# A fused eight-layer kernel: state-space layer transposed with a cross block, its projections and convolution in a new order, the experts' 64-row products made adjacent, the first transform moved ahead

## What was changed

- State-space layer. The result is computed transposed (channels on the partitions): the decayed scores become the moving operand, x the weights with 64 columns, and two heads of a pair write to partitions 0 to 63 and 64 to 127. The state is gone; in its place a third 128 x 128 block for each head (the cross block) takes the first block's positions to the second's, with the scores of both. The transposes of y and their evacuations are gone; the sums of squares are products of TensorE with a column of ones; D is added from the convolved x by one operation for each half.
- Projections: products of the first chunk start after two of the four transposes, half of the gate's products are placed between the second and the third chunk, and the gate is computed transposed.
- Convolution: VectorE does 9 of 12 units, five ahead of the loop, one just before its first product and three in it. For the B and C channels of chunks 1 to 3, ScalarE scales the four taps from PSUM and GpSimd adds them. The silu of chunks 2 and 3 stands in the middle of the loop.
- Experts: the tail's second product uses 64 rows without padding; the two halves of slots lie in different halves of the rows, and their products are next to each other. Two more weight transfers for each expert.
- Third layer: its 64-row products alternate between the two halves of the rows.
- Fifth layer: the first transform stands ahead of the third and fourth transposes.

```diff
                 for dst, src in [(ew13[e % 2][:, 0:EXP_HID], I["L1_ffn_w1"][e]),
                                  (ew13[e % 2][:, EXP_HID:EXP_HID + TAIL], I["L1_ffn_w3"][e][:, FULL:EXP_HID]),
-                                 (ew13[e % 2][:, EXP_HID + TAIL:2 * EXP_HID], I["L1_ffn_w3"][e][:, 0:FULL]),
+                                 (ew13[e % 2][:, EXP_HID + TAIL:W13 - FULL], I["L1_ffn_w1"][e][:, FULL:EXP_HID]),
+                                 (ew13[e % 2][:, W13 - FULL:W13], I["L1_ffn_w3"][e][:, 0:FULL]),
                                  (ew2[e % 2][:, 0:NFB - 1], w2[0:FULL, :].rearrange("(j p) m -> p j m", p=P)),
+                                 (ew2[e % 2][0:TAIL, NFB - 1, :], w2[FULL:EXP_HID, :]),
                                  (ew2[e % 2][P - TAIL:P, NFB - 1, :], w2[FULL:EXP_HID, :])]:
...
+            def bc_conv(c):
+
+                pool.wait_ge(s_tap, c)
+                acc = xc[:, 2, CHUNK * c:CHUNK * (c + 1)].rearrange("p (b t) -> p b t", b=2)
+                for j in range(1, 4):
+                    src = tap2[(c - 1) % 2][:, j - 1, :].rearrange("p (b t) -> p b t", b=2)
+                    ins = g.tensor_tensor(acc[:, :, j:SEQ], acc[:, :, j:SEQ], src[:, :, 0:SEQ - j], ALU.add)
+                    if j < 3:
+                        link(ins)
+                ins.then_inc(s_convb, 1)
...
             pool.wait_ge(s_dexp, 1)
             decayed_x(0)
+            pool.wait_ge(s_sz, 2 * NC)
             for b in range(BATCH):
                 if b + 2 < BATCH:
                     decay_matrices(b + 2)
-
-                pool.wait_ge(s_yi, b + 1)
-                pool.wait_ge(s_xs, b + 1)
-                second = xdd[:, b % 2, 1]
-                g.tensor_tensor(second, second, yst[:, b % 2], ALU.add).then_inc(s_yd2, 1)
-                if b == 7:
-                    ln_rstd(6, 1)
                 if b + 1 < BATCH:
                     decayed_x(b + 1)
-
+                if b == 0:
+                    bc_conv(3)
+                t = slice(SEQ * b, SEQ * (b + 1))
                 pool.wait_ge(s_yd, b + 1)
-                pool.wait_ge(s_sz, 2 * NC)
-                g.tensor_tensor(ygt[:, b % 2], ygt[:, b % 2], sz[:, 2 * b:2 * b + 2, :], ALU.mult).then_inc(s_yg, 1)
+                g.tensor_tensor(ygT[:, :, t], ygT[:, :, t], szT[:, :, t], ALU.mult).then_inc(s_yg, 1)
...
+            def x_raw_out(c, k):
+                act.wait_ge(s_xbc, 3 * c + k + 1)
+                dst = xraw[:, k, CHUNK * c:CHUNK * (c + 1)] if k < 2 else bcraw
+                a.activation(dst, ps[:, 4 + k, :], ACT.Copy).then_inc(s_raw, 1)
+
+            def bc_taps_out(c):
+                act.wait_ge(s_xbc, 3 * c + 3)
+                if c >= 3:
+                    act.wait_ge(s_convb, c - 2)
+                a.activation(xc[:, 2, CHUNK * c:CHUNK * (c + 1)], ps[:, 6, :], ACT.Identity,
+                             bias=cols[:, 5:6], scale=cols[:, 17:18])
+                for j in range(1, 4):
+                    ins = a.activation(tap2[(c - 1) % 2][:, j - 1, :], ps[:, 6, :], ACT.Copy, scale=cols[:, 17 - j:18 - j])
+                ins.then_inc(s_tap, 1)
...
+            def bc_silu(c):
...
+            def z_out(n):
+                c, k = divmod(n, 2)
+                act.wait_ge(s_z, n + 1)
+                a.activation(szT[:, k, CHUNK * c:CHUNK * (c + 1)], ps[:, n % 4, :], ACT.Silu).then_inc(s_sz, 1)
+
+            ln_apply(5, 0)
+            ln_apply(5, 1)
+            xT_out(6, 0)
+            ln_apply(5, 2)
+            xT_out(6, 1)
+            x_raw_out(0, 0)
+            ln_apply(5, 3)
+            xT_out(6, 2)
+            x_raw_out(0, 1)
+            x_raw_out(0, 2)
+            xT_out(6, 3)
+            x_raw_out(1, 0)
+            x_raw_out(1, 1)
+            bc_taps_out(1)
+            act.wait_ge(s_hd, 16 * N_HD)
+            a.activation(hd[:, 2, :], hd[:, 0, :], ACT.Exp).then_inc(s_ea, 1)
+            act.wait_ge(s_sp1, 1)
+            a.activation(d_n, d_n, ACT.Exp).then_inc(s_actc, 1)
+            act.wait_ge(s_actc, 1)
+            a.activation(d_l, d_n, ACT.Ln, bias=1.0).then_inc(s_sp2, 1)
+            x_silu(0)
+            bc_silu(0)
+            for n in range(4):
+                z_out(n)
+            for c in (2, 3):
+                x_raw_out(c, 0)
+                x_raw_out(c, 1)
+                bc_taps_out(c)
+            for n in range(4, 2 * NC):
+                z_out(n)
+            bc_silu(1)
+            x_silu(1)
+            act.wait_ge(s_cum, 1)
+            a.activation(dexp, ps[:, 7, 64:96].rearrange("p (b h) -> p b h", b=BATCH), ACT.Exp).then_inc(s_dexp, 1)
+
+            def decays_out(u):
+                act.wait_ge(s_lp, u + 1)
+                if u >= 4:
+                    act.wait_ge(s_yq, (u - 4) // 2 + 1)
+                a.activation(mring[:, u % 4], ps[:, 4 + u % 2, 0:3 * P].rearrange("p (k t) -> p k t", k=3),
+                             ACT.Exp).then_inc(s_le, 1)
             def squares(b):
-
                 act.wait_ge(s_yg, b + 1)
-                if b:
-                    act.wait_ge(s_sq, b)
-                for i in range(2):
-                    t = 2 * b + i
-                    ins = a.activation(sqj[:, i], ygt[:, b % 2, i, :], ACT.Square, accum_out=ssv[:, t:t + 1])
-                ins.then_inc(s_sq, 1)
-
-            def yT_out(b):
-                act.wait_ge(s_yt, b + 1)
-                a.activation(ygT[:, :, SEQ * b:SEQ * (b + 1)], ps[:, 3, :].rearrange("p (k t) -> p k t", k=2),
-                             ACT.Copy).then_inc(s_ygT, 1)
-
-            def decays_out(p):
-                act.wait_ge(s_lp, p + 1)
-                if p >= 3:
-                    act.wait_ge(s_yq, p - 2)
-                a.activation(mring[:, p % 3], ps[:, 4 + p % 2, :].rearrange("p (h k t) -> p h k t", h=2, k=2),
-                             ACT.Exp).then_inc(s_le, 1)
-
-            decays_out(0)
-            decays_out(1)
-            for p in range(2 * BATCH):
-                b, half = divmod(p, 2)
-                if half == 0:
-                    act.wait_ge(s_stp, b + 1)
-                    a.activation(state[0:NSTATE, b % 2], ps[0:NSTATE, 6, 0:D_INNER], ACT.Copy).then_inc(s_st, 1)
-                if p + 2 < 2 * BATCH:
-                    decays_out(p + 2)
-                if p == 8:
-                    convolved(3)
-                if half and b:
+                if b >= 2:
+                    act.wait_ge(s_ssp, b - 1)
+                a.activation(sqT[:, b % 2], ygT[:, :, SEQ * b:SEQ * (b + 1)], ACT.Square).then_inc(s_sq, 1)
+
+            for u in range(N_HEADS3 * BATCH):
+                b, h = divmod(u, N_HEADS3)
+                if u == 16:
+                    for c in (2, 3):
+                        x_silu(c)
+                        bc_silu(c)
+                decays_out(u)
+                if h == 2 and b:
                     squares(b - 1)
-                if half == 0 and b >= 2:
-                    yT_out(b - 2)
+                if h == 3 and b in (5, 7):
+                    ln_apply(6, (b - 5) // 2)
...
+                within = ps[:, 6, 0:2 * SEQ].rearrange("p (i t) -> p i t", i=2)[:, :, 0:P]
+                v.tensor_tensor(gts[:, b % 2, 0:2, :], within, tri[:].unsqueeze(1).broadcast_to([P, 2, P]), ALU.mult)
+                v.tensor_copy(gts[:, b % 2, 2, :], ps[:, 6, P:2 * P]).then_inc(s_gts, 1)
+
+            def decayed_scores(u):
+                b = u // N_HEADS3
+                dve.wait_ge(s_le, u + 1)
+                dve.wait_ge(s_gts, b + 1)
+                v.tensor_tensor(mring[:, u % 4], mring[:, u % 4], gts[:, b % 2], ALU.mult).then_inc(s_mm, 1)
             def add_d(b):
+                t = slice(SEQ * b, SEQ * (b + 1))
                 dve.wait_ge(s_yq, 2 * b + 2)
-                dve.wait_ge(s_yd2, b + 1)
-                if b >= 2:
-                    dve.wait_ge(s_yt, b - 1)
-                    dve.wait_ge(s_sq, b - 1)
-                v.tensor_tensor(ygt[:, b % 2], ps[:, ssd_bank(b), :].rearrange("p (t c) -> p t c", t=2),
-                                xdd[:, b % 2].rearrange("p t h e -> p t (h e)"), ALU.add).then_inc(s_yd, 1)
+                for k in range(2):
+                    ins = v.scalar_tensor_tensor(out=ygT[:, k, t], in0=xc[:, k, t], scalar=dcol[:, k:k + 1],
+                                                 in1=ps[:, ssd_bank(b), SEQ * k:SEQ * (k + 1)],
+                                                 op0=ALU.mult, op1=ALU.add)
+                ins.then_inc(s_yd, 1)
...
             xs_out(0)
             scores_out(0)
-            dve.wait_ge(s_dexp, 1)
-            for p in range(2 * BATCH):
-                b, half = divmod(p, 2)
-                dve.wait_ge(s_le, p + 1)
-                dve.wait_ge(s_gts, b + 1)
-                v.tensor_tensor(mring[:, p % 3], mring[:, p % 3], gts[:, b % 2].unsqueeze(1).broadcast_to([P, 2, 2, P]),
-                                ALU.mult).then_inc(s_mm, 1)
-                if half == 0:
-                    if b:
-                        add_d(b - 1)
```

(253 more changed lines are left out.)

221 lines of the change are left out of this document (77 added, 144 removed).

## What the kernel has to compute

```python
# fourth layer: 8 experts, top 2, capacity 80 slots for each expert and batch, hidden size 448
h1 = einsum('ebcm,emh->ebch', dispatch, w1)
h3 = einsum('ebcm,emh->ebch', dispatch, w3)
expert_out = einsum('ebch,ehm->ebcm', silu(h1) * h3, w2)

# seventh layer: d_inner 256, 4 heads of 64, state size 64
zxbcdt = u @ W_in.T                          # z 256 | x 256, B 64, C 64 | dt 4
dt = softplus(dt + dt_bias)
xBC = silu(causal_conv4(xBC) + conv_b)       # 4 taps along the sequence, each channel its own
# per head: y[t] = sum over s <= t of (C_t . B_s) exp(sum of A*dt over (s, t]) * dt_s * x_s
y = y + x * D
y = y * silu(z)
y = y * rsqrt(mean(y * y, axis=-1) + 1e-5) * norm_w
return y @ W_out.T
```

## Where the time went without the edit

| | before |
|---|---|
| time, median of 3 runs | 542.91 us (541.69 to 543.25) |
| time of the profiled execution | 542.98 us |
| its span in the profile | 541.3 us |
| busy TensorE matmul / weight load | 459.0 us (85%) / 344.9 us (64%) |
| busy VectorE / ScalarE / GpSimd | 330.0 us (61%) / 222.1 us (41%) / 205.0 us (38%) |
| chain that ended last, by engine | PE 60%, DVE 18%, POOL 9%, ACT 6%, issue 5% |

### Profiler output for the unedited kernel

How to read it: one execution, slowest core, us unless ns; L and a number is a source line. 1 busy time by engine, 2 the same in 40 slices (tenths; PEclk the granted TensorE clock), 3 DMA queues, 4 the chain that set the end, 5 groups by cost and what they waited for, 6 DMA issues and landing times.

```text
span 541.3 us, 7464 instructions
## 1 busy us (share of the span) xinstructions
PE 459.0 (85%) x2575; PEld 344.9 (64%) x2575; DVE 330.0 (61%) x872; ACT 222.1 (41%) x442; POOL 205.0 (38%) x272
## 2 busy tenths in 40 slices
PE   4788989899977999999999897792669868998892
PEld 2457559567873776666666796391536746887772
DVE  1787965299437783223333057766848979857584
ACT  1325643784150355333333221027175942363434
POOL 3596795000043791000000026577133025664624
PEclk9999999999968999999999998797667977999898
DMA  7920000200000000212220000000000000000002
GB/s 146 243 48 2 0 2 23 80 1 2 1 0 0 2 0 2 51 52 59 71 75 1 2 1 1 0 2 0 0 0 2 0 0 1 2 0 2 1 2 78
DMA packets 22718, 12.93 MB, mean 24 GB/s; under 512 B 5644, under 2 KB 22424, under 8 KB 22680
## 3 DMA queue, kind: packets, MB, share of 16 engines
q1 hardware_dynamic: 22680, 12.45, 9.0%
HBM read 11.40 MB, written 1.05 MB: 23 GB/s over the span
## 4 chain that ended last, share of the span: by engine, by line
PE 60%; DVE 18%; POOL 9%; ACT 6%; issue 5%; DMA 1%; SPq 1%; POOLq 0%; DVEq 0%; ACTq 0%
PE ps L1755 6%; PE ps L1780 6%; DVE arena_b L1346 5%; PE ps L1783 5%; PE ps L1808 3%; PE ps L1595 3%; PE ps L1637 3%; POOL rstd L552 3%; PE ps L1602 3%; PE ps L1655 2%; PE ps L1645 2%; PE ps L1731 2%; PE ps L1830 2%; PE ps L1487 1%; PE ps L1515 1%
## 5 line engine op out<-in xcount | busy, mean ns | idle before, releaser
L550 POOL TENSOR_SCALAR nmr<-mv 128x4 f32<-128x4 f32 x32 | 7.6, 238 | 210.6 <-DVE mv L1076 209.5
L1248 DVE TENSOR_TENSOR arena_a<-ps,arena_b 128x320 f32<-128x320 f32 (+1 forms) x64 | 31.4, 492 | 65.1 <-PE ps L1783 55.5
L869 ACT ACTIVATE arena_b<-ps 128x320 f32<-128x320 f32 (+1 forms) x64 | 27.7, 435 | 59.9 <-PE ps L1780 59.8
L1780 PE MATMUL ps<-arena_b,arena_a 128*128 128x320 f32 x128 | 45.5, 437 | 1.9 <-DVE arena_a L1248 1.0
L1081 DVE TENSOR_SCALAR x_tok<-x_tok,mv,rstd 128x128 f32<-128x128 f32 x72 | 33.3, 521 | 19.6 <-POOL nmr L553 19.5
L1071 DVE TENSOR_TENSOR x_tok<-ps,x_tok 128x512 f32<-128x512 f32 x20 | 13.6, 679 | 39.4 <-PE ps L1808 20.1
L1755 PE MATMUL ps<-arena_a 128*128 128x320 f32 x128 | 35.9, 433 | 0.6 <-DVE arena_a L1248 0.6
L552 POOL TENSOR_TENSOR rstd<-rstd,mhalf 128x4 f32<-128x4 f32 x32 | 34.6, 1080 | 2.7
L1346 DVE SCALAR_TENSOR_TENSOR arena_b<-arena_a,cols,arena_b 128x510 f32<-128x510 f32 (+2 forms) x36 | 34.7, 965 | 1.3
L621 POOL TENSOR_TENSOR arena_a<-arena_a 128x640 f32<-128x640 f32 x16 | 27.4, 1746 | 18.6 <-DVE arena_a L1221 15.1
L728 ACT ACTIVATE x_tok<-x_tok,nmr,rstd 128x128 f32<-128x128 f32 x56 | 23.2, 482 | 25.9 <-POOL nmr L553 25.9
(11 more groups left out here) (281 smaller groups left out, 1084.3 us busy)
## 6 DMA issues: line engine op xcount, KB each, us to landing
arena_a<-in_L_ffn_w SPq DMA_DIRECT2D x16, 192.0 KB, 2.9
arena_a<-in_L_ffn_w SPq DMA_DIRECT2D x8, 224.0 KB, 2.3
x_tok<-in_L_attn_x SPq DMA_DIRECT2D x4, 256.0 KB, 7.2
out<-x_tok SPq DMA_DIRECT2D x4, 256.0 KB, 2.3
arena_a<-in_L_ffn_w SPq DMA_DIRECT2D x2, 256.0 KB, 6.7
arena_a<-in_L_attn_W_q SPq DMA_DIRECT2D x1, 512.0 KB, 5.2
arena_a<-in_L_attn_W_k SPq DMA_DIRECT2D x1, 512.0 KB, 6.9
arena_a<-in_L_attn_W_v SPq DMA_DIRECT2D x1, 512.0 KB, 6.7
```

The lines of the kernel that those rows point to most:

```text
L869: a.activation(esil[dst, n % 2, :], ps[src, 4 + n % 2, 0:HALF_SLOTS], ACT.Silu).then_inc(s_sil, 1)
L1248: v.tensor_tensor(eh[r, e % 2, j, HALF_SLOTS * hb:HALF_SLOTS * (hb + 1)], ps[r, (6 if full else 4) + m % 2, 0:HALF_SLOTS], esil[r, m % 2, ...
L1780: te.matmul(ps[:, 4 + n % 2, 0:HALF_SLOTS], ew13[e % 2][:, P * j:P * (j + 1)], rhs, start=True, stop=True).then_inc(s_eh1, 1)
```

## A guess before measuring

The prediction took TensorE to bound the experts, VectorE's taps the stretch ahead of the loop, and VectorE, then TensorE and latencies, the loop: 4.5 + 8 + 7 + 2 = 21 us saved, so 522 us, range 508 to 537.

## Timing with the edit

The edit cost 3.6% of the run time.

| | before | after |
|---|---|---|
| time, median | 542.35 us (541.69 to 543.25) | 562.68 us (560.51 to 563.76) |
| after / before, 95% interval | | 1.0356 [1.0331, 1.0382] |
| span of the profiled execution | 541.3 us | 558.8 us |
| busy TensorE matmul | 459.0 us (85%) | 464.5 us (83%) |
| busy VectorE / ScalarE / GpSimd | 330.0 / 222.1 / 205.0 us | 328.4 / 225.1 / 211.1 us |

A forecast was written before the change was run, and what follows sets the result against it.

The forecast's parts named there:

- TensorE net -9 us in the loop: State-space loop: longer decay sums and added sums of squares outweighed by cheaper y and dropped parts, TensorE net -9 us.
- decay sums: State-space loop, TensorE: decay sums grow by half, +9.9 us.
- y: State-space loop, TensorE: calls grow from 64 to 96 but halve if column halves overlap, 18.6 to 14.9 us.
- the sums of squares: State-space loop, TensorE: sums of squares add about 4 us.
- the parts that went: State-space loop, TensorE: first state, its application, y transposes and B transposes go, 18.9 us together.
- The silu block stalls the middle, and 7 us remain as the gain of the loop: State-space loop: silu of chunks 2 and 3 stalls the middle, against TensorE's and other savings; 7 us taken as gain.
- The strongest other way that the prediction named: No halves overlap, experts give nothing, y +11, silu block of about 8 us stops everything: 549 us; no separate chance given.
- VectorE gives way early in the loop: State-space loop: VectorE, busy 22.06 of 26 us before, gives way early; later TensorE and latencies bind; no separate size.
- Five units of taps remain ahead of the loop, and ScalarE ends last, near 430 instead of 438: Ahead of the state-space loop: VectorE's taps fall from nine units to five, some 12 us less; 8 us taken as gain.
- Eight tail pairs of the experts save 4.5 us if they overlap: Experts' second product: eight pairs of 64-row tail calls, assumed to overlap, save 0.56 us each, 4.5 us.
- the term of about 1 us for it: Third layer: its pairs of 64-row products give about 1 us, partly hidden.

## Review

### Why the prediction was wrong

The forecast was 522 us, 21 us faster; the kernel took 562.68 us, 20 us slower. The step that failed is the loop over the batches, which was taken to become 7 us shorter. **The main cause is this state-space loop, which from its first to its last gating product takes 74.5 us instead of 60.1.** More than half of that is TensorE at its lower clock behind short waits: with the waits filled by 44 useless products the loop took 66.6 us, and filling the single wait of 2.79 us with 12 of them brought the whole kernel from 562.68 to 555.38 us. The rest is ScalarE's silu block as a wait (3.5 us) and the one-column products for the sums of squares (3.0 us): with waits filled, the block left out and three of four sums left out, the loop took 60.1 us. These shares hold in this order of removal; the loop before had dips of its clock too, and what they cost it was not measured.

Step by step, as the prediction put it:

- *TensorE net -9 us in the loop.* The sign was wrong. The terms were taken from sums over the whole loop, which mix both clock levels. With the clock at full speed and no wait, one batch passes TensorE in 7.05 us, where it took 6.81 before: 0.24 us more, 1.9 us in the loop. By the starts of the products in these two batches, decay sums came to +8.4 us for eight batches (+9.9 predicted), y to -1.3 (-3.7 predicted), the sums of squares to +7.3 (+4 predicted), the parts that went (the state, its application, the transposes of y and B) to -15.0 (-18.9 predicted), and the scores, which had no term, to +2.4. (The sum's 0.31 us for a call of y is 0.29 by its own row.)
- *The silu block stalls the middle, and 7 us remain as the gain of the loop.* The block was priced as a wait. Its price is the wait and the clock behind it: after 2.79 us of waiting TensorE ran at 0.50 for some 14 us, busy nearly throughout, and the same 8 records went from 1.05 to 1.87 us. Leaving the block out gained 9.1 us. It stood where its result was needed at once, the next x transposes in TensorE's order; in the kernel before, the block in the loop was for a chunk whose first x transposes came a batch later, and TensorE was busy 7.83 of the 8 us around it (477 to 485 us).
- *The clock was not in the sum.* The strongest other way that the prediction named, 549 us, had halves that do not overlap and the silu block of 8 us. The halves do overlap, and still it came out 14 us beyond that.
- *VectorE gives way early in the loop.* It did not: from 437 to 463 us it was busy 25.44 of 26 us (22.06 before), and two of TensorE's waits there (1.34 us at 444.6, 1.74 at 455.6) ended on its decayed scores. What this cost no run tells by itself.
- *Five units of taps remain ahead of the loop, and ScalarE ends last, near 430 instead of 438.* VectorE was relieved as said (23.2 instead of 29.9 us from 399 to 437 us), but ScalarE ended at 436.7 us. It waited 5.7 us for products that TensorE made only after the 16 dt products, and then the four passes for each scaled chunk (2.5 us), the gate's silu and four table loads of 1.28 us filled the time to the loop. 2 us came of the 8 predicted, and the first gate was 1.7 us later than before.
- *Eight tail pairs of the experts save 4.5 us if they overlap.* They overlap in part: 0.74 us for a pair, where a quarter of the old sixteen records gives 1.08, and the product behind it takes 0.1 us longer. Saved are 0.14 us an expert, 1.1 us in all. That the next layer began 2.4 us earlier is no measure of it, since 1.45 us of that lead was there ahead of the experts. The third layer's 32 records of 64 rows, alternating between the halves, take 1.99 us instead of 3.43, and the products after next begin 1.0 us earlier (91.69 instead of 92.70 us); the term of about 1 us for it was right. The Trainium skill (TensorE: Matmul & The Clock Gate, Part 3) says that products in different row or column groups run concurrently; the trace agrees that they overlap, at 1.5 to 1.7 times the speed for two.
- *The lead does not reach the end.* With the experts, the third layer and the transform changed but the state-space layer left as it was, the ratio to the kernel before was 1.0057 [1.0008, 1.0106]: in the profiled execution the old loop began 3.2 us earlier, ran at clock 0.50 from 437 to 463 us, with TensorE busy 26.00 of 26 us, and took 64.9 us instead of 60.1. Together these parts gained no time at the end; singly they were not tried.

What stays open: why the clock fell where it did in that last run, and what made the last 3 us of the growth (1.7 ahead of the first gate, 1.4 behind the last); neither was tried by an experiment.

### What to carry to other kernels

Price work on a bottleneck TensorE by rows at one clock level, not by sums over a stretch that mixes both, and count each call that a transposed form adds, one-column sums included. A short in-order wait of TensorE costs more than its length when its clock falls behind it and TensorE is what the loop then waits for: before moving work into a loop, ask at which instruction of TensorE's order its result is needed. Placing it some batches ahead of that is the obvious remedy, which no run here tried. A gain upstream is worth something only after the later stages have been seen to keep it.

### What the runs showed of the hardware that was not expected

- Added work made the kernel faster: 12 products placed in a wait of 2.79 us gained 7.3 us, and in that run's trace (an execution of 564.66 us) the granted clock stayed at 1.00 from 481 to 493 us, where it had fallen to 0.50.
- Being busy did not by itself bring the clock back at once: TensorE was busy 26.00 of 26 us at 0.50 in one stretch, 16 of 16 us at 0.50 and 0.75 in another.
- Not every short wait was followed by a fall: the kernel before waits 1.60 us at 489.0 us, and its clock is 1.00 from 485 to 493 us.
- Not every filled dip won time: with useless products in four more waits the clock was 1.00 from 445 to 461 us instead of 0.81 and 0.61, and the first four gates still spanned 33.1 us (32.1 without), with VectorE busy 7.8 of each 8 us.
- A product of one column with weights of 128 x 128 costs as much as one of 128 columns: at full clock 8 records take 0.91 us up to the next product, 0.114 each, and 16 records of 128 columns behind them 1.87 us, 0.117 each. The Trainium skill (TensorEngine Tiling (Array Packing), Instruction Overhead) says that a free size of 1 takes as long as one of 60; here, with a new weight load each time, it is no less than one of 128.
